# A setup stage that waits for less: first batch, part of the constants and two weights, with the second attention's weights stored as layouts

### What does this kernel compute?

```python
x = L0_attn_x                                               # (8, 512, 128)
x = x + _L0_attn_ref(_layernorm(x), w_qkv, w_out)           # local + dilated + global softmax, 16 heads
x = x + _L0_ffn_ref(_layernorm(x), ...)                     # 7 experts, top 2, and a shared one
x = x + _L1_attn_ref(_layernorm(x), W_qkv, W_out)           # below
x = x + _L1_ffn_ref(_layernorm(x), ...)                     # 8 experts, two rounds, layer norm
```

```python
def _apply_rope(x, cos_sin):
    x1, x2 = x[..., 0::2], x[..., 1::2]
    ...
    out = jnp.stack([x1 * cos - x2 * sin, x1 * sin + x2 * cos], axis=-1)
    return out.reshape(x.shape)
qkv = jnp.einsum('bti,oi->bto', x, W_qkv)     # W_qkv is (384, 128): the kernel needs its transpose
...
return jnp.einsum('bti,oi->bto', o, W_out)
```

### Which lines change?

SyncE's loads are put in another order: batch 0 of X first, then the first 804 of the 2163 columns of the constants (the tables are ordered so that the ones which the first prologue reads come first), then the first attention's two weights. The block waits for these alone. The seven other batches, the other columns and three weight layouts of the second attention (transposed, rotated, output) are issued in the same block and counted on a semaphore `late`; VectorE waits for it ahead of the statistics of batch 1. The transposed and rotated weights now are inputs, prepared on the host, so the four transposes and four copies go. The minus sign of the rotation moves from the rotated weights into the `sin` table.

```diff
             def norm_stats(b, turn):
+                if not due and b == 1:
+                    dve.wait_ge(const["late"], 16 * LATER)
...
+    soon = at["minus_half"][1]
...
         @block.sync
         def _(sp):
-            sp.dma_start(C[:, :], c_dram).then_inc(s_c, 16)
             sp.dma_start(X[:, 0:NT, :], x_dram[0].rearrange("(t p) d -> p t d", p=P)).then_inc(s_x, 16)
-            sp.dma_start(raw[:, 0:3, :], w1qkv.rearrange("(t p) i -> p t i", p=P)).then_inc(s_raw, 16)
-            sp.dma_start(raw[:, 3, :], w1out).then_inc(s_raw, 16)
+            sp.dma_start(C[:, 0:soon], c_dram[:, 0:soon]).then_inc(s_c, 16)
             sp.dma_start(W0[:, :], w0qkv).then_inc(s_w, 16)
             sp.dma_start(WO0[:, :], w0out).then_inc(s_w, 16)
             for b in range(1, B):
                 sp.dma_start(X[:, b * NT:(b + 1) * NT, :], x_dram[b].rearrange("(t p) d -> p t d", p=P)
-                             ).then_inc(s_x, 16)
+                             ).then_inc(s_late, 16)
+            sp.dma_start(C[:, soon:], c_dram[:, soon:]).then_inc(s_late, 16)
+            sp.dma_start(W1[:, :], w1qkv).then_inc(s_late, 16)
+            sp.dma_start(WR1[:, :], w1rot).then_inc(s_late, 16)
+            sp.dma_start(WO1[:, :], w1out).then_inc(s_late, 16)
             sp.wait_ge(s_w, 32)
-            sp.wait_ge(s_x, 16 * B)
+            sp.wait_ge(s_x, 16)
...
-            dve.wait_ge(s_t, 1)
-            dve.tensor_copy(W1[:, :], ps[:, 0:3 * D]).then_inc(s_v, 1)
-            dve.tensor_copy(WO1[:, :], ps[:, 3 * D:4 * D]).then_inc(s_v, 1)
-            pairs = ps[:, 0:2 * D].rearrange("p (f two) -> p f two", two=2)
-            turned = WR1[:, :].rearrange("p (f two) -> p f two", two=2)
-            dve.tensor_scalar(turned[:, :, 0], pairs[:, :, 1], -1.0, None, ALU.mult).then_inc(s_v, 1)
-            dve.tensor_copy(turned[:, :, 1], pairs[:, :, 0]).then_inc(s_v, 1)
-
-        @block.tensor
-        def _(pe):
-            pe.wait_ge(s_c, 16)
-            pe.wait_ge(s_raw, 32)
-            for t in range(4):
-                m = pe.transpose(ps[:, t * P:(t + 1) * P], raw[:, t, :], const["ident"])
-            m.then_inc(s_t, 1)
```

More of the change, by code:

```diff
@@ L1267, in constants @@
         "ident": np.eye(P, dtype=np.float32),
+        "ones": np.ones((P, P), np.float32),
+        "before": np.where(p[:, None] < p[None, :], np.float32(1), np.float32(0)),
+        "dil": np.tile(dil[:, None], (1, P)),
         "later": np.where(p[:, None] > p[None, :], -big, np.float32(0)),
@@ L1271, in constants @@
         "marks": marks,
-        "dil": np.tile(dil[:, None], (1, P)),
         "pick": pick.reshape(P, 3 * HG * OC),
         "minus_half": np.full((P, B * NT), -0.5, np.float32),
-        "before": np.where(p[:, None] < p[None, :], np.float32(1), np.float32(0)),
         "column_less": np.tile(np.arange(8, dtype=np.float32) - 8, (P, 1)),
@@ L1284, in constants @@
         "powers": np.tile(8.0 ** np.arange(6, dtype=np.float32), (P, 1)),
-        "ones": np.ones((P, P), np.float32),
         "column": np.tile(np.arange(8, dtype=np.float32), (P, 1)),
         "cos": np.cos(angle),
-        "sin": np.sin(angle),
+        "sin": np.sin(angle) * np.where(p % 2 == 0, np.float32(-1), np.float32(1))[:, None],
     }
@@ L1294, in constants, with setup @@
     return np.concatenate([a.astype(np.float32) for a in parts.values()], axis=1), at
-def setup(nc, ctx, c_dram, at, x_dram, X, w0qkv, w0out, w1qkv, w1out):
+def setup(nc, ctx, c_dram, at, x_dram, X, w0qkv, w0out, w1qkv, w1out, w1rot, s_late):
     def sb(name, shape, dt=F32):
@@ L1309, in setup @@
     const = {name: C[:, a:b] for name, (a, b) in at.items()}
+    const["late"] = s_late
     for i, name in enumerate(("ident", "ones", "before", "dil", "later")):
         const[name + "_b"] = CB[:, i * P:(i + 1) * P]
+    soon = at["minus_half"][1]
     with nc.cleanup_on_exit(), ExitStack() as inner:
[L1313 to L1316, removed]
+        s_c, s_x, s_w, s_cb = (nc.alloc_semaphore(name="su_" + n) for n in ("c", "x", "w", "cb"))
         block = inner.enter_context(nc.Block())
@@ L1372 @@
 USED1 = 39
+LATER = 11
 RING1 = 3
@@ L2348, in build @@
 def build(nc, c, x, w0qkv, w0out, router, gate, up, down, sgate, sup, sdown, w1qkv, w1out, gate_w, gate_b, w1, b1, w2, b2,
-          gamma, beta, out):
+          gamma, beta, w1rot, out):
     at = constants()[1]
@@ L2353, in build @@
         X = ctx.enter_context(nc.sbuf_tensor("X", [P, B * NT, D], F32))
-        const, attn0, attn1 = setup(nc, ctx, c, at, x, X, w0qkv, w0out, w1qkv, w1out)
+        s_late = nc.alloc_semaphore(name="late")
+        const, attn0, attn1 = setup(nc, ctx, c, at, x, X, w0qkv, w0out, w1qkv, w1out, w1rot, s_late)
         parts = nc.dram_tensor("qk_parts", [2, 2, SPLIT * DH, H, S], BF16).ap()
@@ L2385 @@
         arrays[name] = np.ascontiguousarray(inputs[name])
+    turned = np.ascontiguousarray(arrays["L1_attn_W_qkv"].T)
+    arrays["L1_attn_W_qkv"] = turned
+    arrays["L1_attn_W_out"] = np.ascontiguousarray(arrays["L1_attn_W_out"].T)
+    arrays["L1_attn_W_rot"] = np.ascontiguousarray(turned[:, :2 * D].reshape(D, D, 2)[:, :, ::-1].reshape(D, 2 * D))
     arrays["L0_ffn_router_w"] = np.ascontiguousarray(arrays["L0_ffn_router_w"].T)
```

### What did one profiled run look like?

How to read it: one execution, slowest core, us unless ns; L and a number is a source line. 1 busy time by engine, 2 the same in 40 slices (tenths; PEclk the granted TensorE clock), 3 DMA queues, 4 the chain that set the end, 5 groups by cost and what they waited for, 6 DMA issues and landing times. The chain is left out here.

```text
span 1598.2 us, 36810 instructions
## 1 busy us (share of the span) xinstructions
PE 1377.7 (86%) x12519; PEld 924.5 (58%) x12646; DVE 1068.3 (67%) x2710; ACT 894.7 (56%) x1594; POOL 654.2 (41%) x984
## 2 busy tenths in 40 slices
PE   2799999999999997998999972899999999944866
PEld 1255555555555554766999971355555555534866
DVE  4678778787877763674444444677787887844656
ACT  1567676767767665622444430366666666632666
POOL 2223332323333222055333326656667553342736
PEclk8699999999999998999999995799999999976978
DMA  4211212112121102350111113333433222205653
GB/s 128 66 42 38 59 41 63 53 37 63 35 59 43 62 6 92 90 85 14 49 50 48 49 33 55 84 82 70 113 79 102 71 89 72 68 35 157 213 144 106
DMA packets 91848, 113.65 MB, mean 71 GB/s; under 512 B 13075, under 2 KB 75570, under 8 KB 91538
## 3 DMA queue, kind: packets, MB, share of 16 engines
q1 hardware_dynamic: 74930, 89.74, 19.9%
q0 software_dynamic: 16736, 21.55, 5.7%
HBM read 71.78 MB, written 38.95 MB: 69 GB/s over the span
## 5 line engine op out<-in xcount | busy, mean ns | idle before, releaser
L522 DVE TENSOR_REDUCE wm<-wsm 128x16 f32<-128x512 f32 x512 | 330.1, 685 | 112.4 <-PE wsm L770 109.5
L956 ACT ACTIVATE we<-wst 128x1024 f32<-128x1024 f32 x320 | 325.1, 1023 | 119.9 <-PE wst L803 109.1
L518 DVE TENSOR_REDUCE cnm<-csm 128x1 f32<-128x512 f32 (+3 forms) x352 | 213.8, 637 | 49.4 <-PE csm L767 47.2
L956 ACT ACTIVATE ce<-cst 128x896 f32<-128x896 f32 (+1 forms) x256 | 173.7, 699 | 113.9 <-PE cst L798 75.5
L770 PE MATMUL wsm<-wks,wqs 96*128 96x512 bf16 x512 | 172.1, 391 | 9.8 <-DVE wm L522 6.2
L763 PE MATMUL csm<-cks,cqs 96*128 96x256 bf16 (+3 forms) x512 | 131.8, 309 | 13.8 <-DVE cnm L518 10.1
L803 PE MATMUL wst<-wqs,wks 128*128 128x512 bf16 x417 | 128.3, 383 | 13.3 <-issue 12.0
L2033 PE MATMUL abup<-abxt,abws 128*128 128x128 f32 x1120 | 138.5, 278 | 0.4 <-ACT abxt L2059 0.4
L2033 PEld LDWEIGHTS abup<-abxt,abws 128*128 128x128 f32 x1120 | 132.4, 194 | 0.7 <-ACT abxt L2059 0.7
L837 PE MATMUL woa<-we,wv 128*32 128x128 f32 (+2 forms) x2560 | 130.5, 340 | 0.0
L1058 POOL TENSOR_TENSOR wdif<-wglb,wloc 128x16 f32<-128x16 f32 x32 | 7.1, 221 | 289.7 <-DVE wloc L544 289.7
(11 more groups left out here) (330 smaller groups left out, 3012.3 us busy)
## 6 DMA issues: line engine op xcount, KB each, us to landing
wqs<-qk_parts SPq DMA_DIRECT2D x96, 96.0 KB
wks<-qk_parts SPq DMA_DIRECT2D x96, 96.0 KB
cqs<-qk_parts SPq DMA_DIRECT2D x96, 96.0 KB
cks<-qk_parts SPq DMA_DIRECT2D x96, 96.0 KB
b1r<-rows SPq DMA_DIRECT2D x39, 194.0 KB, 2.7
qk_parts<-wpt SPq DMA_DIRECT2D x48, 128.0 KB
qk_parts<-cpt SPq DMA_DIRECT2D x48, 128.0 KB
b0r<-rows SPq DMA_DIRECT2D x39, 130.0 KB, 2.5
```

Source lines behind the costliest of these rows:

```text
L518: dve.tensor_reduce(NM[:, n % 2, first:first + heads, t], got, AX.X, ALU.max).then_inc(s_mx, 1)
L522: dve.tensor_reduce(M[:, n % 2, hs, t, :].rearrange("p (w f) -> p w f", f=DIL), SM[:, j % 2, :].rearrange("p (w i f) -> p w f i", w=NT, f= ...
L956: act.activation(E[:, e_slot(g, i), 0:width], ST[:, (U * g + i) % 2, 0:width], ACT.Exp, scale=SCALE).then_inc(s_ex, 1)
```

### How fast was the old version?

| what | value |
|---|---|
| time, median of 3 runs | 1601.72 us |
| the profiled execution, its own time | 1599.95 us |
| its span in the trace | 1598.2 us |
| TensorE busy | 1377.7 us (86% of the span) |
| VectorE busy | 1068.3 us (67%) |
| ScalarE busy | 894.7 us (56%) |
| GpSimd busy | 654.2 us (41%) |
| HBM traffic | 69 GB/s over the span |
| granted TensorE clock, mean | 0.94 of full speed |

### Faster or slower?

The edit hardly moved the run time (-0.3%).

| | before | after |
|---|---|---|
| time, median of 12 runs each | 1601.57 us | 1596.58 us |
| the profiled execution, its own time | 1599.95 us | 1596.15 us |
| its span | 1598.2 us | 1594.4 us |
| mean granted clock of TensorE | 0.940 | 0.937 |

The ratio is 0.997 with a 95% interval of 0.9959 to 0.9981: 4.99 us between the medians, 3.0 to 6.6 us by the interval. The two profiled executions differ by 3.8 us.

The account below looks back on a forecast made before the run. SyncE alone was taken to set the setup's time, first by waiting for X, after the change by issuing. First statistics 4.4 us earlier, kept to the end, gave 1601.7 - 4.4 = 1597.3 us, range 1593.8 to 1600.6.

Parts of the forecast that it names:

- What bounded the stage: Setup block before the change: SyncE alone sets the time, waiting 4.5 us for X, then about 0.9 us to leave.
- The transposes and copies: Setup block: done by 10.2 us, beside SyncE's wait for X, so removing them gains nothing by itself.
- What remains of the setup: Setup block after the change: issuing eleven late loads ends at 10.3 us (8.5 to 11.5), first statistics near 11.2 us.
- The step that failed: SyncE's issues of X: 0.88 us each, read as paced by the draining queue, which moves 256 KB in 0.90 us.
- The estimate of 10.3 us: Setup block after the change: likeliest end of SyncE's issuing, within 8.5 to 11.5 us.
- The wait for the late loads: Ahead of batch 1's statistics: costs nothing, data land near 15 us, needed 17.2 us after the first statistics.
- That all of the gain is kept: From first statistics to kernel end: one chain behind the first batch, so the 4.4 us gain is kept.
- The rival named in the prediction: TensorE's clock falls before the first projections or meets later stages differently: about 1605.5 us; chance of slower 0.05.
- The sum: Whole kernel: 1601.7 us less the 4.4 us gained at the first statistics gives 1597.3 us.

### Why the prediction came out as it did

**The main cause.** The kernel before left its setup block only when the last of 3.7 MB had landed, at about 14.7 us, although the first batch's prologue needs about a quarter of it (914 KB). The change lets the block end when SyncE has issued its loads, at 10.71 us. With nothing but the wait for all loads added to the changed kernel, the first statistics went back from 11.67 to 15.68 us and the time to that of the kernel before (1599.56 against 1599.61 us in the same session). The layouts alone, with the old order of loads and the old wait, gave nothing: 1599.89 us.

**What bounded the stage** was named rightly: SyncE's 4.5 us wait for X, followed by 0.9 us for leaving the block. The latter was 0.94 to 0.96 us in the changed kernel and in the three other kernels in which SyncE left the block last (the wait put back, the layouts alone, the late batches in long rows).

**The transposes and copies** were said to lie beside that wait and to be worth nothing. That held: with them removed alone the first statistics started at 15.85 us, against 15.67 us before.

**What remains of the setup** was said to be the issuing of the eleven late loads (those that the block no longer waits for), ending at 10.3 us, with an entry near 11.2 us and a gain of 4.4 us. It ended at 10.71 us, the entry was at 11.67 us, the gain there 4.00 us. That issuing is indeed what holds the block was shown by taking it out: with the late loads issued from the next block, the first statistics started at 6.73 us and the time fell to 1589.16 us, 0.9934 of the kernel before (1599.61 us).

**The step that failed is the reason given for the pace of the issuing.** The prediction saw 0.88 us for the issue of one batch beside 0.90 us for moving its 256 KB, and read the issuing as paced by the bytes that the queue drains. But 0.88 us was an average over issues of 0.43 to 1.17 us, and that two numbers agree doesn't make one the reason for the other. With the same bytes in rows of 2 KB in place of 512 B, the seven issues took 3.28 us, less than their 1.84 MB take to move (5.3 to 6.5 us, an estimate from the 284 to 345 GB/s of those microseconds), against 5.62 us in the changed kernel (4.61 to 6.18 us over all five kernels with rows of 512 B), and SyncE's issuing ended at 8.57 us. The number of pieces counts. In the changed kernel the first four of the seven issues took 0.43 to 0.51 us and the next three 1.56, 1.01 and 0.83 us, for batches of one shape, so it isn't a fixed cost per piece; it suggests pieces piling up behind one another. Whether the limit that they pile up against sits in the queue or in SyncE's own issuing was not separated, and once it is reached the pace may well be that at which the queue works the pieces off. The estimate of 10.3 us came out near all the same, which was luck in part: the change leaves the seven batches in their 512 B rows, so a pace read from the kernel before could serve whatever its reason.

**The wait for the late loads** ahead of batch 1's statistics was said to cost nothing, as they land near 15 us and batch 1 is needed 17.2 us after the first statistics. In the changed kernel the last of them landed at about 15.7 us, and batch 1's statistics start at 29.00 us, right behind a memset that ends at 28.96 us.

**That all of the gain is kept** holds only roughly. In the profiled executions the lead is 4.00 us at the entry, 2.76 us at 69 us, 2.0 us at the start of the second mixture's expert matmuls (1457.7 us) and 3.8 us at the end; what brings it back there is open. What was given back by 69 us goes with TensorE's clock: 0.93 for four microseconds in the middle of the first score tiles before, 0.50 there after. An early entry isn't needed for this, and the missing transposes don't suffice for it. The kernel with the layouts alone enters as late as the kernel before, and it too ran that stretch at 0.50 and reached the second group's maxima 1.29 us later than it. The kernel with the wait put back has no early transposes, and it too had 0.93 for four microseconds there and reached those maxima at 72.20 us, against 72.13 us before. The three kernels that enter early (the change, the issues moved out of the block, the long rows) all had the slow stretch, 11.04 us for its 16 score reductions, so that an early entry favours it isn't excluded. The clock's steps fell differently against the same work: in the six traces the first drop to 0.50 came 14.9 to 16.9 us after the first statistics. The Trainium skill, page "TensorE: Matmul & The Clock Gate", section "Part 1: The HAM clock gate (the "warmup" mystery)", says that the window in which the clock's monitor watches TensorE is free-running and isn't reset when a kernel starts. That spread fits it; with one trace of each kernel no run here shows that it is the reason. The rival named in the prediction, a clock that falls at a worse moment and costs more than the setup gives, thus can happen, but with about 1.1 us of size here.

**The sum**, 1601.7 - 4.4 = 1597.3 us, stands 0.7 us from the measured median of 1596.58 us. That it is so near is luck in part: its gain rests on a wrong reason for the pace of the issuing and on a lead that wandered on its way to the end. The difference of the medians (4.99 us) is larger than what the two traces show at the entry (4.00 us); its interval of 3.0 to 6.6 us holds both.

### What carries over to other kernels?

A stage that ends with "everything loaded" pays for the last byte; order the loads by first use, wait for the first user's alone, and give the rest a semaphore that is waited for where it is first read. Then look at what the wait hid: here it was the issuing itself, since an engine that must issue eleven transfers before it can leave a block holds all the others, and moving the issues behind the block's end brought the first statistics forward by 4.94 us more, after 4.00 us for removing the wait (by the medians 10.5 us in all, against 5.0 us, each against the kernel before of its own session). When two durations agree, change one of their causes before calling one the reason for the other.

### What did the hardware show unexpectedly?

Issuing a load from SyncE isn't a fixed cost: 0.43 to 0.51 us for most loads with little ahead of them, 1.01 and 1.56 us for two batches of 512 rows in the changed kernel with several ahead, and the same seven loads took 5.62 us there and 4.80 us in one execution of a kernel whose setup differs only in what it waits for. With 128 rows of 2 KB per batch all seven took 0.43 us each.

The clock that the windows print for the first 24 us is 1.00, but TensorE did not run at full speed there. The kernel before, by instruction of one line (ns, min/median/max, first and last start us): the projections of batch 0 and of the later batches, of one shape:

```profile
L735 PE MATMUL wmi<-wxnT,w x28: 591/593/1221, 38.8 to 503.8; 128*128 128x512 f32 x28
...
L735 PE MATMUL wst<-wxnT,w x4: 927/1062/1222, 21.4 to 24.1; 128*128 128x512 f32 x4
```

At 21 to 24 us one took 1062 ns in the median, against 593 ns for the later batches and 1221 ns for the slowest of them. So a printed 1.00 ahead of the first busy stretch has to be held against the duration of a known matmul. The setup's own four transposes can be compared in the same way, in the kernel before, with four of their shape in the first attention (at 36.89 us, where the windows print 0.50, and at 136.12 us, where they print 1.00):

```profile
7.89 1.09 PE L1351 MATMUL w1ps<-const,w1raw 128*128 128x128 f32 x4 [7.89 <-DMA w1raw<-L_attn_W_out]
...
36.89 1.09 PE L713 MATMUL wmi<-const,wxn 128*128 128x128 f32 x4 [9.09 <-DVE wxn L471]
...
136.12 0.60 PE L713 MATMUL wmi<-const,wxn 128*128 128x128 f32 x4
```

They took 1.09 us together, as at 0.50, and not 0.60 us. So there was no full clock at that point that they could have kept up, against what the prediction's rival supposed when it had the clock fall for want of the early transposes.
